# Attention slots reordered, and the causal mask added by TensorE in a three-stage decoder kernel

## The edit

- TensorE writes the causal mask (now bf16) into the four score banks by a product with the identity, waits for that, and adds the scores to it; VectorE reads the maxima from PSUM and subtracts them on the way from PSUM to SBUF. GpSimd no longer subtracts.
- TensorE projects pair i-1 ahead of the scores of pair i+1, no longer behind them.
- The halves of a q or k product go to two banks, M1 and S(0), and ScalarE moves each half by itself; its order in the slot is new: the copy of T stands ahead of the q/k move and the exponential, and the copy of the attention output (oT) stands between the last two halves.
- At the start the query weights come in four pieces and the key weights in two, and VectorE, not GpSimd, takes the low part of the first x.

```diff
-                def masked(i, r):
+                def row_max(i, r):
                     dve.wait_ge(s_done, i + 1)
+                    dve.tensor_reduce(neg_max[:, i % 2, r, :], S(r).rearrange("p (h k) -> p h k", k=L), AX.X, ALU.max,
+                                      negate=True).then_inc(max_done, 1)
+
+                def shift(i, r):
                     if i >= 2:
                         dve.wait_ge(t_done, 4 * (i - 2) + r + 1)
+                    dve.wait_ge(max_done, 4 * i + r + 1)
                     dve.tensor_tensor(by_head(i, r), S(r).rearrange("p (h k) -> p h k", k=L),
-                                      mask[:, :].unsqueeze(1).broadcast_to([P, HC, L]), ALU.add).then_inc(masked_done, 1)
-
-                def row_max(i, r):
-                    dve.wait_ge(masked_done, 4 * i + r + 1)
-                    dve.tensor_reduce(neg_max[:, i % 2, r, :], by_head(i, r), AX.X, ALU.max, negate=True)\
-                       .then_inc(max_done, 1)
+                                      neg_max[:, i % 2, r, :].unsqueeze(2).broadcast_to([P, HC, L]),
+                                      ALU.add).then_inc(shift_done, 1)
...
                 for i in range(-1, last_slot + 1):
+                    if is_pair(i - 1):
+                        y(i - 1)
                     for r in range(4):
                         if is_pair(i + 1):
-                            masked(i + 1, r)
                             row_max(i + 1, r)
-                        if r == 1 and is_pair(i - 1):
-                            y(i - 1)
-                        if r == 2 and is_pair(i - 1):
-                            row_stats(i - 1)
+                            shift(i + 1, r)
+                    if is_pair(i - 1):
+                        row_stats(i - 1)
...
                 def scores(i):
                     t = i // 2
-                    pe.wait_ge(kq_ready, 4 * t + 4)
+                    pe.wait_ge(kq_ready, min(8 * t + (12 if i % 2 else 8), 8 * NT))
                     if i >= 1:
-                        pe.wait_ge(masked_done, 4 * i)
+                        pe.wait_ge(shift_done, 4 * i)
+                    for r in range(4):
+                        ins = pe.matmul(S(r).rearrange("p (h k) -> p h k", k=L), identb[:, :],
+                                        mask[:, :].unsqueeze(1).broadcast_to([P, HC, L]), start=True, stop=False,
+                                        skip_group_check=True)
+                    ins.then_inc(masked, 1)
+                    pe.wait_ge(masked, i + 1)
...
                 for i in range(first_slot, last_slot + 1):
+                    if is_pair(i - 1):
+                        project(i - 1)
                     if is_pair(i + 1):
                         scores(i + 1)
-                    if is_pair(i - 1):
-                        project(i - 1)
...
+                for i in range(-1, last_slot):
                     products = kq_of(i)
-                    for r in range(4):
-                        if is_pair(i + 1):
-                            exp(i + 1, r)
-                        if r == 1 and products:
-                            if i == -2:
-                                act.wait_ge(par_ready, 2)
-                            kq(*products[0])
-                        if r == 2 and is_pair(i + 1):
-                            v(i + 1)
-                        if is_pair(i):
-                            evacuate(i, r)
-                        if r == 0 and i < -1:
-                            high_piece(i + 6)
-                            if i == -2:
-                                split_x(1)
+                    if is_pair(i):
+                        evacuate(i, 0)
                     if products:
-                        kq(*products[1])
+                        kq(*products[0], 0)
+                    if is_pair(i + 1):
+                        exp(i + 1, 0)
+                    if is_pair(i):
+                        evacuate(i, 1)
+                    if products:
+                        kq(*products[0], 1)
+                    if is_pair(i + 1):
+                        exp(i + 1, 1)
+                    if is_pair(i):
+                        evacuate(i, 2)
+                    if is_pair(i + 1):
+                        exp(i + 1, 2)
+                    if is_pair(i):
+                        evacuate(i, 3)
+                    if is_pair(i + 1):
+                        v(i + 1)
+                        exp(i + 1, 3)
+                    if products:
+                        kq(*products[1], 0)
                     if is_pair(i):
                         oT(i)
+                    if products:
+                        kq(*products[1], 1)
```

More of the change, by code:

```diff
@@ L56, in low_part, with attention_phase @@
     return pool.tensor_tensor(split[rows], raw[rows], split[rows].bitcast(F32), ALU.subtract)
-def attention_phase(nc, ident, x_d, xT_d, wT_d, b_d, bo_d, bv_d, y1, stats, cross, xwT_d, xwv_d, xwoT_d, xbo_d,
+def attention_phase(nc, ident, identb, x_d, xT_d, wT_d, b_d, bo_d, bv_d, y1, stats, cross, xwT_d, xwv_d, xwoT_d, xbo_d,
                     ctx_d):
@@ L88, in attention_phase @@
         v_stat = sb("v_stat", [P, 2, 2, H // 2, 2 * HD])
-        mask = sb("mask", [P, L])
+        mask = sb("mask", [P, L], BF16)
         neg_max, sums, inv_sum = (sb(n, [P, 2, 4, HC]) for n in ("neg_max", "sums", "inv_sum"))
@@ L100, in S @@
             return ps[:, 2 + r, :]
-        pieces = [(1, 0, DC // 2), (1, DC // 2, DC), (0, 0, DC), (2, 0, DC), (3, 0, DC)]
+        kq_bank = (M1, S(0))
+        pieces = [(1, cc, cc + 1) for cc in range(DC)] + [(0, 0, DC // 2), (0, DC // 2, DC), (2, 0, DC), (3, 0, DC)]
+        keys_w, values_w, output_w = DC, DC + 2, DC + 3
         w_in = [sem(f"w_in{i}") for i in range(len(pieces))]
@@ L109, in attention_phase @@
         xT_in, xThi_ready, xT_ready = sem("xT_in"), sem("xThi_ready"), sem("xT_ready")
+        first_x_hi, first_x_lo = sem("first_x_hi"), sem("first_x_lo")
         xres_in, xb_ready = [sem("xres_in0"), sem("xres_in1")], sem("xb_ready")
         kq_done, kq_ready, v_done, v_ready = sem("kq_done"), sem("kq_ready"), sem("v_done"), sem("v_ready")
-        s_done, masked_done, max_done, shift_done = (sem(n) for n in ("s_done", "masked_done", "max_done", "shift_done"))
+        s_done, masked, max_done, shift_done = (sem(n) for n in ("s_done", "masked", "max_done", "shift_done"))
         exp_done, sum_done, inv_done, div_done = (sem(n) for n in ("exp_done", "sum_done", "inv_done", "div_done"))
@@ L145, in _ @@
                 for i, (w, first, end) in enumerate(pieces):
+                    if i == values_w:
+                        sp.wait_ge(first_x_lo, 2)
+                        load_xT(1)
                     sp.dma_start(staged(i), wT_d[w][:, first:end, :]).then_inc(w_in[i], 16)
-                    if i == 1:
+                    if i == keys_w - 1:
                         sp.dma_start(bq_col[:, :], b_d[0]).then_inc(bias_in, 16)
                         sp.dma_start(bk_col[:, :], b_d[1]).then_inc(bias_in, 16)
[L150 to L153, removed]
+                sp.dma_start(bv_col[:, :], bv_d).then_inc(bv_in, 16)
                 sp.dma_start(bo_all[:, :], bo_d).then_inc(bo_in, 16)
@@ L165, in _ @@
                 for t in range(2, NT):
-                    sp.wait_ge(xT_ready, t)
+                    sp.wait_ge(xT_ready, t - 1)
                     load_xT(t)
@@ L191, in low_x @@
                 def low_x(t):
-                    pool.wait_ge(xThi_ready, t + 1)
+                    pool.wait_ge(xThi_ready, t)
                     pool.tensor_tensor(xT_lo[t % 2][:, :, :], xT[:, :, :], xT_hi[t % 2][:, :, :].bitcast(F32),
                                        ALU.subtract).then_inc(xT_ready, 1)
-                low_x(0)
+                low_x(1)
                 pool.wait_ge(bv_in, 16)
@@ L199, in _ @@
                     .then_inc(wide_ready, 1)
-                low_x(1)
                 def residual(i):
@@ L208, in by_head @@
                     return prob[:, i % 2, r, :].rearrange("p (h k) -> p h k", k=L)
[L210 to L214, removed]
                 def divide(i, r):
@@ L222, in _ @@
                 for i in range(first_slot, last_slot):
-                    if is_pair(i + 1):
-                        for r in range(4):
-                            shift(i + 1, r)
                     if is_pair(i):
@@ L250, in split_x, with split_first_x @@
                     act.activation(xT_hi[t % 2][:, :, :], xT[:, :, :], ACT.Copy).then_inc(xThi_ready, 1)
+                def split_first_x():
+                    act.wait_ge(xT_in, 16)
+                    for half in range(2):
+                        cs = slice(DC // 2 * half, DC // 2 * half + DC // 2)
+                        act.activation(xT_hi[0][:, cs, :], xT[:, cs, :], ACT.Copy).then_inc(first_x_hi, 1)
                 def high_piece(i):
@@ L254, in high_piece, with kq @@
                     act.activation(split_of(w_hi, i), staged(i), ACT.Copy).then_inc(w_hi_ready, 1)
```

(117 more changed lines are left out.)

## The computation

```python
q = (x @ Wq.T + bq).reshape(b, l, h, hd).transpose(0, 2, 1, 3)
k = (x @ Wk.T + bk).reshape(b, l, h, hd).transpose(0, 2, 1, 3)
v = (x @ Wv.T + bv).reshape(b, l, h, hd).transpose(0, 2, 1, 3)
scores = jnp.einsum('bhqd,bhkd->bhqk', q, k) / math.sqrt(hd)
scores = jnp.where(causal, scores, -jnp.inf)
att = jax.nn.softmax(scores, axis=-1)
out = jnp.einsum('bhqk,bhkd->bhqd', att, v)
out = out.transpose(0, 2, 1, 3).reshape(b, l, d)
return out @ Wo.T + bo
```

## Baseline

| | before |
|---|---|
| time, median of three runs | 1181.85 us |
| the profiled execution: its own time, its span | 1181.36 us, 1179.6 us |
| TensorE busy, share of the span | 88% |
| first and last scores product | 36.5 us, 386.1 us |
| 150 to 300 us: TensorE busy, granted clock | 113.86 of 150 us, 0.91 |
| 150 to 300 us: VectorE, ScalarE, GpSimd busy | 67.73, 59.71, 65.81 us |
| 520 to 700 us (cross-attention): TensorE busy, granted clock | 180.00 of 180 us, 1.00 |

### Profiler output for the unedited kernel

How to read it: one execution, slowest core, us unless ns; L and a number is a source line. 1 busy time by engine, 2 the same in 40 slices (tenths; PEclk the granted TensorE clock), 3 DMA queues, 4 the chain that set the end, 5 groups by cost and what they waited for, 6 DMA issues and landing times. The chain is left out here.

```text
span 1179.6 us, 25344 instructions
## 1 busy us (share of the span) xinstructions
PE 1033.5 (88%) x9384; PEld 798.6 (68%) x9384; DVE 685.6 (58%) x1362; ACT 594.9 (50%) x1243; POOL 487.8 (41%) x477
## 2 busy tenths in 40 slices
PE   4777778777776668999999999999979999999997
PEld 4666667566665555777776777777667777777774
DVE  3434335433453456888888888888844445444533
ACT  4343443443334455777777777677533434343432
POOL 2444435534354623555545555555322222222222
PEclk9988989989898889999999999999989999999999
DMA  8000001000000027112211122121000000000000
GB/s 249 19 11 28 10 28 34 13 28 11 28 19 10 11 63 232 45 44 49 65 46 44 44 56 50 44 55 43 0 1 1 19 18 0 18 18 18 16 2 37
DMA packets 42646, 45.07 MB, mean 38 GB/s; under 512 B 20960, under 2 KB 26848, under 8 KB 42592
## 3 DMA queue, kind: packets, MB, share of 16 engines
q1 hardware_dynamic: 42592, 44.32, 13.3%
HBM read 31.73 MB, written 4.19 MB: 30 GB/s over the span
## 5 line engine op out<-in xcount | busy, mean ns | idle before, releaser
L1246 POOL TENSOR_TENSOR h_lo<-h,h_hi 128x256 f16<-128x256 f32 x112 | 75.1, 671 | 222.2 <-ACT h_hi L1279 221.4
L700 POOL TENSOR_TENSOR e<-e,q_inv 128x512 f32<-128x512 f32 x128 | 131.0, 1045 | 84.9 <-DVE q_inv L864 82.7
L1367 DVE TENSOR_TENSOR h<-ps_c,gate 128x256 f32<-128x256 f32 x112 | 47.1, 421 | 159.7 <-ACT gate L1275 159.6
L1275 ACT ACTIVATE gate<-ps_c 128x256 f32<-128x256 f32 x112 | 43.0, 384 | 190.5 <-PE ps_c L1440 190.4
L1054 PE MATMUL ps_b<-ident,e 128*128 128x128 f32 x1024 | 134.0, 274 | 1.4 <-POOL e L700 1.3
L1054 PEld LDWEIGHTS ps_b<-ident,e 128*128 128x128 f32 x1024 | 119.2, 142 | 23.3 <-POOL e L700 4.2
L1440 PE MATMUL ps_c<-x2T_hi,wg 128*128 128x256 f16 x448 | 104.6, 274 | 3.3 <-DVEq L1309 3.3
L493 PE MATMUL ps_a<-ident,prob 128*128 128x128 f32 x256 | 43.7, 298 | 71.4 <-ACT probT L292 66.5
L212 POOL TENSOR_TENSOR prob<-prob,neg_max 128x512 f32<-128x512 f32 x64 | 66.6, 1045 | 92.1 <-DVE neg_max L388 92.1
L1440 PE MATMUL ps_c<-x2T_hi,wu 128*128 128x256 f16 x448 | 104.6, 274 | 0.0
L1440 PE MATMUL ps_c<-x2T_lo,wg 128*128 128x256 f16 x448 | 104.6, 274 | 0.0
(11 more groups left out here) (174 smaller groups left out, 2590.3 us busy)
## 6 DMA issues: line engine op xcount, KB each, us to landing
c_raw<-in_ctx SPq DMA_DIRECT2D x32, 256.0 KB, 3.7
x_raw<-y SPq DMA_DIRECT2D x64, 128.0 KB, 2.3
xT<-in_xT SPq DMA_DIRECT2D x8, 512.0 KB, 3.8
xb<-in_x SPq DMA_DIRECT2D x16, 256.0 KB, 2.6
ctxT<-in_ctxT SPq DMA_DIRECT2D x32, 128.0 KB, 2.3
out<-result SPq DMA_DIRECT2D x8, 512.0 KB, 2.8
wg<-in_wgT SPq DMA_DIRECT2D x1, 1792.0 KB, 8.0
wu<-in_wuT SPq DMA_DIRECT2D x1, 1792.0 KB, 12.0
```

What stands on the lines that cost most here:

```text
L700: pool.tensor_tensor(es, es, q_inv[:, n, b, :].unsqueeze(2).broadcast_to([P, XH, HW]), ALU.mult)\
L1246: pool.tensor_tensor(h_lo[:, f, :], h[:, f % 2, :], h_hi[:, f, :], ALU.subtract).then_inc(h_ready, 1)
```

## Timing with the edit

The edit saved 8.3% of the run time.

The changed kernel took 1083.44 us (median of 4 runs, 1082.92 to 1088.17) against 1182.24 us before; the ratio is 0.917, with a 95% interval of 0.9122 to 0.9218. It is 98.8 us faster. The profiled execution has a span of 1082.2 us.

A forecast was written before the change was run, and what follows sets the result against it. The prediction took the attention stage to be bound by TensorE's and ScalarE's program order. A net 4 us per slot over 16 slots, about 64 us, plus perhaps 2 us at the start, led to 1117 us, range 1098 to 1145.

The forecast's parts named there:

- the right cause: Attention stage: copies of T and oT stand on ScalarE behind key moves still waiting for TensorE, so TensorE waits 5.7 us per slot.
- the term for the granted clock: Attention stage: shorter idle stretches give back part of the granted clock, 0.91 there, estimated at 1 us per slot.
- the term for the start: Start of the kernel: the finer pieces may give 2 us more.
- The waits: Attention stage: TensorE's waiting falls from 5.7 us per slot to about 1.5 to 2, saving 3.7 to 4.2 us.
- its terms of 64 and 2 us: Attention stage: net 4 us per slot over 16 slots, about 64 us; start: finer pieces, perhaps 2 us more.
- the mask's time on TensorE: Each attention slot: four mask products cost at most 1.7 us, pipelined about 1 us with the wait for them.
- GpSimd's slack: Attention stage: GpSimd loses a subtraction that only lengthened a chain with slack; no size given.
- The strongest way to the other side: Attention stage: VectorE's longer chain makes TensorE wait 6.5 us per slot, clock falls, about 1210 us; chance of slower 0.04.

## Afterwards

### Why the prediction was right in its cause and too small in its size

**What was off.** The prediction forecast 1117 us and named the right cause, but 1083.44 us lies below its range of 1098 to 1145. The step that failed is the sizing of two terms of its sum: the term for the granted clock, put at 1 us a slot, measured about 2 us, and the term for the start, put at 2 us in all, measured 11.0. The waits gave a little more than forecast too.

**Main cause.** The gain comes from ScalarE's order within a slot; the rest of the change, all told, adds nothing that the times separate. Put alone into the kernel before, the new order took 1085.9 us (ratio 0.9182, 0.9153 to 0.9211); taken alone out of the changed kernel, it left 1187.55 us (ratio 1.0055). In the old order a copy of the transposed probabilities stood behind the move of a q, k or v product that TensorE was still computing, and TensorE's next transpose needed the one bank that this copy frees. ScalarE's work in the stage is the same in both kernels (138.5 and 138.3 us); only what stands ahead of what has changed.

**Right: the waits.** The prediction took 5.7 us of waiting per slot from the trace, laid it to the copies behind the q/k move and to the attention output's copy behind the last move, and expected 1.5 to 2 us to remain. Before, 86.0 us were waited inside the stage over 15 slots, 5.7 us a slot; after, 18.5 us, which is 1.2 us a slot, 11.6 of them behind the attention output, as forecast. It saved 4.5 us a slot where 3.7 to 4.2 were expected. (The prediction's 23.2 us a slot should read 23.3, and its terms of 64 and 2 us lead from 1181.85 to 1116, not 1117; nothing hangs on either.) The two places are both real in the changed kernel: with the copies of T alone put back it took 1156.95 us, and with the attention output's copy put back too, 1187.55 us. In the kernel before, the second place was small, 6.0 us of waits; it was 28.4 us in that last kernel, where the projection stands ahead of the scores.

**Mis-sized: the clock.** The prediction put 1 us per slot on the granted clock, an estimate that no row of its own sizes. In the stage the time fell by 81.1 us. The waits took 67.5 us off and the mask products put about 16.4 us on (15 slots of 1.09 us), which leaves 30.0 us for the clock and all else, 2.0 us a slot. Two readings show that this is about the size of the clock. Cut into stretches of half a microsecond, the windows view finds 20 spells at the lower clock in the stage before, 71.7 us in all, and 2 after, 6.8 us; at half speed the 64.9 us between them cost at most 32 us (an estimate). And with old waits filled with useless products in the kernel before, the stage became 25.0 us shorter and its clock rose from 0.90 to 0.98, with the waits' causes untouched. The trace of the kernel before showed such a spell already, in neighbouring stretches of the windows view (granted clock third from last):

```profile
202.00:206.20 4.20, 4.15 (x34) 3.84 (x32) 3.68 (x6) 1.52 (x4) 2.09 (x2) 1.00 0.48 141
208.70:211.70 3.00, 2.94 (x9) 2.58 (x10) 0.89 (x2) 0.43 (x1) 3.00 (x4) 0.51 0.00 0
211.70:218.00 6.30, 3.95 (x36) 3.20 (x38) 0.89 (x2) 3.23 (x7) 0.79 (x2) 1.00 0.00 0
```

Between the first two, TensorE stood idle for 2.60 us, waiting for a copy of T. Behind that it ran 3.0 us at 0.51, the lower of its two levels, 1.2 of 2.4 GHz, and the matmuls of the value product started 0.43 us apart where later ones started 0.23 us apart. The Trainium skill, page "TensorE: Matmul & The Clock Gate", Part 1, says that "the default state is throttled, and activity releases the throttle"; this trace agrees, with 0.51 behind that wait, 1.00 after 3.0 us of work, and 0.99 over the stage once most of the waits were gone. Not every wait had this price: behind the wait of 2.35 us that ended at 215.83 us, in the third stretch, the clock stayed at 1.00. The stage before had 41 waits of 1 us or more and 20 spells at the lower clock.

**Mis-sized: the start.** The prediction allowed 2 us for the finer pieces of the weights. The first scores came 11.0 us earlier (36.5 to 25.5 us), and in the four kernels with the new start at 25.1 to 26.4 us, in the four with the old one at 36.5 to 40.0. In the old trace the first q product was moved only at 19.67 us, behind the value weights' rounding, which had waited 3.08 us for its transfer; in the new one its first half was moved at 11.94 us. Which of the edits to the start did this was not run by itself.

**Right: the mask's time on TensorE, and GpSimd's slack.** The mask products were put at about 1 us a slot and measured 1.09 on TensorE's timeline. What they cost the whole kernel is less sure: without them the changed kernel's median was only 3.8 us lower, which the intervals do not separate. The subtraction on GpSimd was said to lengthen a chain with slack: with it and the old mask put back into the changed kernel the time was 1079.68 us, not separable from 1083.44, and the mask part alone in the old kernel was worth nothing (ratio 0.9997).

**What the rest of the change is worth.** On top of the order, the rest brings nothing that the times separate (1083.44 against 1085.9 us). That is a cancellation, not an absence of effects. By the traces, the start gains 14.3 us (39.8 to 25.5; the four old starts differ by up to 3.5), the stage loses 17.6 (250.9 to 268.5), and the part behind the stage is 7.6 us shorter. Of the 17.6 us, 12.4 went in the trace with the mask part taken out, an execution 7.5 us faster than the median of its kernel. The part behind the stage ran from 788.2 to 795.8 us over all eight traces, so the 5.3 us that seem to be saved there are not assigned to a cause.

**The strongest way to the other side** was that VectorE's chain and the shared bank S(0) would bring 6.5 us of waits per slot. There were 1.2; one wait of 1.6 us for the shift of S(0) shows in the whole stage.

The Trainium skill, page "Perfetto Trace Analysis", section "Optimizing Tensor Performance", advises rotating independent matmul groups through different PSUM banks, so that moving one out overlaps the next. For the q/k halves no trace shows such a gain: with the order alone and one bank for both halves, no q or k product waited for its bank to be moved out. The 16.2 us there are the scores waiting for the key data itself, a wait that is gone where the projection stands ahead of the scores and the halves are moved singly; neither the two banks nor the projection's new place was run by itself. The advice bears on bank T: before, the four transposes of a pair shared it and waited 62.6 us for copies out of it. A second bank for T might remove that wait too; it was not run, and the stage already uses all eight banks of its PSUM tile.

### What to carry to other kernels

An engine that is 40% busy can still bound the kernel by its order: look for an operation whose input has long been there and that stands behind one still waiting for its input, above all when it frees a bank that TensorE needs next. Read the granted clock just behind such a wait: where it fell, the wait costs twice, once as idle time and once as time at the lower clock, here up to some 30 us on top of 67.5. When a change bundles several ideas, try the reordering by itself first: here it was worth the whole gain, and the mask on TensorE was worth nothing that the times separate.

### What the runs showed of the hardware that was not expected

Useless products made the kernel faster: bf16 products of 512 columns put into old waits, eight at a time, brought 22.6 us (1181.07 to 1158.47), by a granted clock of 0.98 in place of 0.90. And in the old order four more products per pair for the mask, with GpSimd's subtraction moved to VectorE, cost nothing (ratio 0.9997): the clock of the stage stood at 0.93 with them, where it was 0.90.
